# A convolution packed by channel groups, semaphores per bank, and the scan's carried state copied by VectorE instead of ScalarE

## The edit

With `CC = 32` and `CG = 4`, the convolution's 9 products with 128 x 128 diagonals become 3 steps, one for each column offset, of 4 products: 96 rows of contraction hold the three row offsets of 32 channels, and the four groups of 32 channels write to four groups of 32 output partitions. `scanned` and `wB_ready` count single banks, so that the next products of a bank wait for that bank's scan. The copy of the state leaves ScalarE's order, and VectorE makes it ahead of the two scans. Two loads wait for that copy instead of the products.

```diff
-        conv_diag = sb("conv_diag", [P, TAPS, P])
+        conv_diag = sb("conv_diag", [P, CK, CG, CC])
-        x_halo = sb("x_halo", [P, CK, NB, W])
+        x_halo = sb("x_halo", [P, CG, NB, W])
...
             def scan(y, u, j):
...
-                dve.wait_ge(seeded, K + 1)
-                dve.wait_ge(wB_ready, K + 1)
+                dve.wait_ge(wB_ready, 2 * K + 2)
+                if j < 2:
+                    wait(dve, carried, 2 * (NDG * (y - 1) + u) + j + 1)
+                    state = carry[:, u, j, :, :]
+                else:
+                    dve.wait_ge(scanned, 2 * K - 2)
+                    state = hs[:, (j - 2) % RING, :, :, TS]
+                start = wB_ps[:, j % 2, :, 0:GD * SL].rearrange("p b (d t) -> p b d t", t=SL)[:, :, :, 0]
+                nc.vector.tensor_copy(start, state).then_inc(seeded, 1)
+                dve.wait_ge(seeded, K + 1)
...
                 for i in range(HP):
-                    last = nc.vector.tensor_tensor_scan(
+                    nc.vector.tensor_tensor_scan(
...
-                        wB_ps[:, j % 2, i, 0:GD * SL], 0.0, ALU.mult, ALU.add)
-                last.then_inc(scanned, 1)
+                        wB_ps[:, j % 2, i, 0:GD * SL], 0.0, ALU.mult, ALU.add).then_inc(scanned, 1)
...
             def outer(y, v, u, j):
-                wait(pe, scanned, K - 1)
                 for i in range(HP):
+                    wait(pe, scanned, 2 * K + i - 3)
...
-                last.then_inc(wB_ready, 1)
+                    last.then_inc(wB_ready, 1)
...
-                if t < DT and tap < TAPS:
-                    if tap == 0:
-                        pe.wait_ge(halo_loaded, 32 * (DT * n + t) + 32)
+                if t < DT and step % 4 == 0 and step < 4 * CK:
+                    if step == 0:
+                        pe.wait_ge(halo_loaded, 16 * (CK + 1) * (DT * n + t) + 16 * (CK + 1))
...
-                    step = nc.tensor.matmul(row_ps[:, 0:T].rearrange("p (b w) -> p b w", w=W)[:, :, lo:hi],
-                                            conv_diag[:, CK * ky + kx, :],
-                                            x_halo[:, ky, :, lo + kx - 1:hi + kx - 1],
-                                            start=tap == 0, stop=tap == TAPS - 1)
+                    for g in range(CG):
+                        last = nc.tensor.matmul(
+                            row_ps[CC * g:CC * g + CC, 0:T].rearrange("p (b w) -> p b w", w=W)[:, :, lo:hi],
+                            conv_diag[:, kx, g, :], x_halo[:, g, :, lo + kx - 1:hi + kx - 1],
+                            start=step == 0, stop=step == 4 * (CK - 1), skip_group_check=True)
...
                     for j in range(NJ):
                         if u + 1 < NDG or more:
-                            decay(NDG * y + u + 1, (u + 1) % NDG, FPJ * j, FPJ * j + 1)
-                        seed(y, u, j)
-                        if u + 1 < NDG or more:
-                            decay(NDG * y + u + 1, (u + 1) % NDG, FPJ * j + 1, FPJ * j + FPJ)
+                            decay(NDG * y + u + 1, (u + 1) % NDG, FPJ * j, FPJ * j + FPJ)
```

More of the change, by code:

```diff
@@ L1027 @@
 TAPS = CK * CK
+CC = 32
+CG = P // CC
 NTT = 4
@@ L1070, in phase_scan @@
         y_sb = [sb(f"y_sb{v}", [P, NST, GD]) for v in range(2)]
-        conv_k = sb("conv_k", [P, DT, TAPS])
-        conv_diag = sb("conv_diag", [P, TAPS, P])
+        conv_k = sb("conv_k", [P, CK, DT * CG])
+        diag_pair = sb("diag_pair", [P, CC])
+        diag_cc = sb("diag_cc", [P, CC])
+        conv_diag = sb("conv_diag", [P, CK, CG, CC])
         conv_bias = sb("conv_bias", [P, DT])
@@ L1104, in phase_scan @@
         a_ready = sem("a_ready")
+        pad_clear = sem("pad_clear")
+        diag_ready = sem("diag_ready")
         diag_made = sem("diag_made")
@@ L1147, in phase_scan @@
             (dt_bias[:, :], columns(a["L1_conv_dt_bias"], DT)),
-        ] + [(conv_k[:, t, :], a["L1_conv_conv_w"].rearrange("a b o (t p) -> t p (a b o)", p=P)[t])
-             for t in range(DT)] + [
+        ] + [(conv_k[CC * k:CC * k + CC, :, :], a["L1_conv_conv_w"][k].rearrange("x o (t c) -> c x (o t)", c=CC))
+             for k in range(CK)] + [
             (A_log[:, :, half, :], a["L1_conv_A_log"].rearrange("(t p) n -> p t n", p=P)) for half in range(2)]
@@ L1207, in _ @@
                 sp.wait_ge(diag_made, t + 1)
-                sp.dma_start(CD[t], conv_diag[:, :, :].rearrange("p k m -> p (k m)")).then_inc(diag_kept, 16)
+                sp.dma_start(CD[t], conv_diag[:, :, :, :].rearrange("p x g m -> p (x g m)")).then_inc(diag_kept, 16)
             sp.wait_ge(diag_kept, 16 * DT)
@@ L1216, in load_halo @@
                     wait(sp, row_full, full(n - 1, "conv3"))
-                sp.dma_start(x_halo[:, :, :, :].rearrange("p k b w -> p k (b w)"),
-                             XI[t, :, bass.ds(n, CK), :]).then_inc(halo_loaded, 16)
-                sp.dma_start(conv_diag[:, :, :].rearrange("p k m -> p (k m)"), CD[t]).then_inc(halo_loaded, 16)
+                for k in reversed(range(CK)):
+                    sp.dma_start(x_halo[CC * k:CC * k + CC, :, :, :].rearrange("c g b w -> c g (b w)"),
+                                 XI[t, :, bass.ds(n + k, 1), :].rearrange("(g c) r n -> c g (r n)", c=CC)
+                                 ).then_inc(halo_loaded, 16)
+                sp.dma_start(conv_diag[:, :, :, :].rearrange("p x g m -> p (x g m)"), CD[t]).then_inc(halo_loaded, 16)
             def store_xg(n):
@@ L1264, in load_bc @@
                 wait(sp, b_stored, 32 * NSP * NSP * (y + 1))
-                wait(sp, wB_ready, TILES * (y - 1) + 1 if not isinstance(y, int) or y > 0 else 0)
+                wait(sp, seeded, TILES * (y - 1) + 1 if not isinstance(y, int) or y > 0 else 0)
                 for x in range(TAU):
@@ L1303, in row_of_tokens @@
                                 sp.wait_ge(x_stored[j], 32 * TAU * (y + 2))
-                        wait(sp, wB_ready, NJ * unit)
+                        wait(sp, seeded, NJ * unit)
                         load_x(y if u + 1 < NDG else after, (u + 1) % NDG, (u + 1) % 4)
@@ L1390, in keep_carry @@
                 j = NJ - 2 + half
-                pool.wait_ge(scanned, NJ * (NDG * y + u) + j + 1)
+                pool.wait_ge(scanned, 2 * NJ * (NDG * y + u) + 2 * j + 2)
                 nc.gpsimd.tensor_tensor(carry[:, u, half, :, :], hs[:, j % RING, :, :, TS],
@@ L1515, in _ @@
         def _(dve):
+            nc.vector.memset(conv_k[CK * CC:P, :, :], 0.0).then_inc(pad_clear, 1)
+            nc.vector.memset(x_halo[CK * CC:P, :, :, :], 0.0).then_inc(pad_clear, 1)
+            dve.wait_ge(pad_clear, 2)
             dve.wait_ge(s_ready, 1)
+            nc.vector.tensor_tensor(diag_pair[:, :], ident[:, 0:CC], ident[:, CC:2 * CC], ALU.add).then_inc(diag_ready, 1)
+            dve.wait_ge(diag_ready, 1)
+            nc.vector.tensor_tensor(diag_cc[:, :], diag_pair[:, :], ident[:, 2 * CC:3 * CC], ALU.add
+                                    ).then_inc(diag_ready, 1)
+            dve.wait_ge(diag_ready, 2)
             dve.wait_ge(s_const, 16 * NCONST)
@@ L1519, in _ @@
                 wait(dve, diag_kept, 16 * t)
-                for tap in range(TAPS):
-                    last = nc.vector.tensor_scalar(conv_diag[:, tap, :], ident[:, :], conv_k[:, t, tap:tap + 1],
-                                                   None, ALU.mult)
+                for kx in range(CK):
+                    for g in range(CG):
+                        last = nc.vector.tensor_scalar(conv_diag[:, kx, g, :], diag_cc[:, :],
+                                                       conv_k[:, kx, CG * t + g:CG * t + g + 1], None, ALU.mult)
                 last.then_inc(diag_made, 1)
@@ L1588, in _ @@
             pe.wait_ge(a_exp, 1)
-            ORDER = [(1, 1)] + [(y, x) for y in range(CK) for x in range(CK) if (y, x) != (1, 1)]
+            ORDER = [1, 0, 2]
             def outer(y, v, u, j):
@@ L1624, in contract @@
                 q = NST * (NDG * y + u) + st
-                pe.wait_ge(scanned, 2 * q + 2)
+                pe.wait_ge(scanned, 4 * q + 4)
                 wait(pe, fan_taken, q)
@@ L1638, in row_steps @@
             def row_steps(n, s):
-                t, tap = s // CONV, s % CONV
-                if t < DT and tap < TAPS:
-                    if tap == 0:
-                        pe.wait_ge(halo_loaded, 32 * (DT * n + t) + 32)
+                t, step = s // CONV, s % CONV
+                if t < DT and step % 4 == 0 and step < 4 * CK:
+                    if step == 0:
+                        pe.wait_ge(halo_loaded, 16 * (CK + 1) * (DT * n + t) + 16 * (CK + 1))
                         if t > 0:
@@ L1647, in row_steps @@
                             wait(pe, row_dve, by_dve(n - 1, "x_rest3"))
-                    ky, kx = ORDER[tap]
+                    kx = ORDER[step // 4]
                     lo, hi = max(0, 1 - kx), min(W, W + 1 - kx)
-                    step = nc.tensor.matmul(row_ps[:, 0:T].rearrange("p (b w) -> p b w", w=W)[:, :, lo:hi],
```

(16 more changed lines are left out.)

## The computation

```python
x = _layernorm(src, ln1_g, ln1_b)
x = x @ w_in + b_in                                  # 256 -> 512 channels
x = conv_general_dilated(x, conv_w, (1, 1), 'SAME',  # 3 x 3, depthwise
                         feature_group_count=Dn, ...) + conv_b
x = gelu(x).reshape(B, L, Dn)
dt_raw, Bm, Cm = split(x @ w_x, [R, R + N], axis=-1)
dt = softplus(dt_raw @ w_dt + dt_bias)
A = -exp(A_log)
def step(h, inp):
    xt, dtt, Bt, Ct = inp
    dA = exp(dtt[:, :, None] * A)
    h = dA * h + (dtt * xt)[:, :, None] * Bt[:, None, :]
    return h, einsum('bdn,bn->bd', h, Ct)
```

## Baseline

| | |
|---|---|
| median of 3 runs | 27324.57 us (27315.89 to 27339.34) |
| profiled execution, its own time | 27305.21 us |
| span of the profile | 27303.4 us |
| TensorE busy | 21728.1 us, 80% |
| VectorE busy | 20056.7 us, 73% |
| ScalarE busy | 17230.1 us, 63% |
| GpSimd busy | 9824.9 us, 36% |

### Profiler output for the unedited kernel

The page is one execution under the profiler, slowest core; times in us unless marked ns, Lnnn a source line. Parts: engine busy times, 40 slices in busy tenths (PEclk is TensorE's granted clock), DMA queues, the critical chain, the costliest instruction groups (busy, mean ns, idle before and its releaser), DMA issues. The chain is left out here.

```text
span 27303.4 us, 548101 instructions
## 1 busy us (share of the span) xinstructions
PE 21728.1 (80%) x140484; PEld 11632.0 (43%) x140484; DVE 20056.7 (73%) x24099; ACT 17230.1 (63%) x48102; POOL 9824.9 (36%) x22607
## 2 busy tenths in 40 slices
PE   8777777775888888888888888888888888887555
PEld 5455555552444444444444444444444444443333
DVE  4566666664888888888888888888888888889222
ACT  3344444344777777777777777777777777777111
POOL 0000000003444444444444444444444444444111
PEclk9888888887999999999999999999999999999777
DMA  4322222222222222222222222222222222221222
GB/s 150 98 74 72 72 74 73 72 69 56 50 51 50 51 53 51 51 53 51 50 53 51 51 53 51 51 51 51 51 52 51 51 51 51 51 51 26 77 75 74
DMA packets 4199800, 1634.23 MB, mean 60 GB/s; under 512 B 3415553, under 2 KB 3942530, under 8 KB 4196499
## 3 DMA queue, kind: packets, MB, share of 16 engines
q1 hardware_dynamic: 4196499, 1596.75, 24.7%
HBM read 1084.70 MB, written 511.12 MB: 58 GB/s over the span
## 5 line engine op out<-in xcount | busy, mean ns | idle before, releaser
L1543 DVE TENSOR_TENSOR_SCAN s_hs<-s_dA,s_wB_ps 128x480 f32<-128x480 f32 x14336 | 15464.4, 1136 | 3131.9 <-ACT s_wB_ps L1730 2701.1
L1740 ACT ACTIVATE s_dA<-s_dt_ps,s_A_sb 128x224 f32<-128x224 f32 x28672 | 11432.0, 463 | 4223.8 <-PE s_dt_ps L1618 2941.1
L1605 PE MATMUL s_wB_ps<-s_x_diag,s_b_rows 126*128 126x224 bf16 x28672 | 6955.3, 400 | 1968.3 <-DVE s_hs L1543 1818.6
L1605 PEld LDWEIGHTS s_wB_ps<-s_x_diag,s_b_rows 126*128 126x128 bf16 x28672 | 3107.3, 122 | 6140.0 <-DVE s_hs L1543 4578.0
L1618 PE MATMUL s_dt_ps<-s_dt_rows,s_pick 72*128 72x448 bf16 x14336 | 4589.4, 385 | 1005.0 <-ACT s_dA L1740 993.9
L1401 POOL TENSOR_TENSOR s_own<-s_fan,s_mask 128x224 f32<-128x224 f32 x3584 | 2257.0, 630 | 8003.7 <-ACT s_fan L1752 7996.0
L1631 PE MATMUL s_fan_ps<-s_hs,s_c_cols 128*32 128x224 f32 x57344 | 3802.0, 382 | 2.6 <-DVE s_hs L1543 2.3
L1618 PEld LDWEIGHTS s_dt_ps<-s_dt_rows,s_pick 72*128 72x128 bf16 x14336 | 1874.7, 131 | 2760.8 <-ACT s_dA L1740 2080.7
L1631 PEld LDWEIGHTS s_fan_ps<-s_hs,s_c_cols 128*32 128x32 f32 x57344 | 1690.7, 111 | 1474.0 <-issue 1045.5
L942 ACT ACTIVATE b_probs<-b_scores,b_neg_max 128x256 f32<-128x256 f32 x1568 | 722.0, 473 | 2053.4 <-DVE b_neg_max L699 2053.4
L1650 PE MATMUL s_row_ps<-s_x_halo,s_conv_diag 128*128 128x440 f32 (+1 forms) x4032 | 1941.0, 566 | 74.4 <-DMA s_conv_diag<-CD 74.4
(11 more groups left out here) (190 smaller groups left out, 21779.0 us busy)
## 6 DMA issues: line engine op xcount, KB each, us to landing
s_x_diag<-XR SPq DMA_DIRECT2D x6272, 36.0 KB
s_x_halo<-XI SPq DMA_DIRECT2D x224, 672.0 KB, 4.4
s_conv_diag<-CD SPq DMA_DIRECT2D x224, 576.0 KB, 5.5
b_k_sel<-KT SPq DMA_DIRECT2D x1568, 64.0 KB, 1.8
b_v_sel<-VN SPq DMA_DIRECT2D x1568, 64.0 KB, 2.2
DTR<-s_dts SPq DMA_DIRECT2D x1344, 56.0 KB, 3.7
XR<-s_xs SPq DMA_DIRECT2D x2352, 32.0 KB, 1.9
s_dt_rows<-DTR SPq DMA_DIRECT2D x896, 84.0 KB
```

Of the source, the lines that this page charges most:

```text
L1543: last = nc.vector.tensor_tensor_scan(hs[:, j % RING, i, :, :].rearrange("p d t -> p (d t)"), dA[u % 2][:, st, HP * half + i, :, :].rearra ...
L1605: last = nc.tensor.matmul(by_time[:, 1 + TAU * g:1 + TAU * g + TAU, :], b_rows[v][:, (NG * st + g) * PAIRS_B + p, :], x_diag[u % 2][:, :, ...
L1740: step = nc.scalar.activation(dA[u % 2][:, :, :, d, 1:SL].rearrange("n s p t -> n p s t"), dt_ps[:, f % 2, i * T // 2:(i + 1) * T // 2].re ...
```

## A guess before measuring

VectorE's chain was taken to bound the scan; tiles falling from 2.594 to 2.50 us save about 0.70 ms, convolution and leftovers 0.15 ms. 27.32 - 0.85 gives about 26.47 ms; predicted 26,450 us, between 25,950 and 26,900.

## Measured

The kernel now needs 1.5% less time.

The kernel takes 26895.04 us (median of 4 runs, 26883.78 to 26909.85) where the kernel before takes 27320.23 us beside it: a ratio of 0.9845, with a 95% interval of 0.9828 to 0.9862. That is faster by 425 us. 870 us had been forecast.

A forecast was written before the change was run, and what follows sets the result against it.

The forecast's parts named there:

- That VectorE's chain binds, and that the queue leaves it: Scan stage: VectorE's chain sets the time; moving the state copy takes ScalarE's queue out, saving 0.10 us a tile.
- the gap of 1.07 us at a change of unit: Unit change in the scan: VectorE stands 1.07 us, as ScalarE's copy comes behind decays that await the previous unit's last scan.
- The price of VectorE's own copy: Each scan tile: about 0.23 us for copying 64 columns on VectorE, plus an estimated 0.08 us waiting on that copy.
- 0.03 us a tile for waits that stay: Scan stage: VectorE's waiting left after the copy moves, put at 0.03 us in each tile.
- the mean of 0.437 us of waiting: VectorE's idle time per scan tile before the change: 3131.9 us over 7,168 tiles, 2701.1 us ending with ScalarE's copy.
- 0.15 ms more for TensorE's shorter convolution and the leftovers: Packed convolution: earlier products and ScalarE's shorter queue remove leftover waits, 0.15 ms, partly in two token rows before the scans.
- The rival of the prediction: Scan tile: copy 0.29, wait on itself 0.20, leftover 0.03 us; 0.52 instead of 0.437 us, about 27,900 us; chance of slower 0.09.

## Looking back

### Why the prediction had the direction right and twice the size

The main cause of the measured 425 us, where 870 were forecast, is the move of the carried state's copy into VectorE's order. Alone it takes the kernel from 27278.69 to 26775.81 us (ratio 0.9814), because VectorE no longer waits for a copy that stands in ScalarE's queue behind decays. It also sets a pace of 2.43 us a tile (19.44 us for a unit of 8 tiles without projections and with hardly any convolution, a quiet unit) that the other two parts of the change do not lower: with the packed convolution added the ratio is 0.9822, with the per-bank semaphores alone added 0.9872, and with both 0.9845. The parts overlap, so shares depend on the order in which they are counted: the packed convolution alone gains 361 us too. The semaphores alone were not run.

- **That VectorE's chain binds, and that the queue leaves it: right.** The 2701.1 us that VectorE had waited behind ScalarE's copy went to none, the gap of 1.07 us at a change of unit with them. The row of that gap (the scan at 14006.82 us) names TensorE's products as what ended it; the copy for that tile ended last, as the prediction had read it:

```profile
14006.46 0.23 ACT L1730 ACTIVATE s_wB_ps<-s_carry 128x64 f32<-128x64 f32 x1
```

- **The price of VectorE's own copy: right, a little high.** 0.23 us of copy and 0.08 us for the wait on it were forecast, and with 2.157 us of scans 2.467 us a tile. The copies took 0.237 us in the mean, and a quiet tile 2.430 us in all. The 37 ns less are worth 265 us over 7,168 tiles. No row of the kernel before had shown the 0.08 us; after the change the scans stood idle for 0.079 us a tile (565.9 us over 7,168).
- **0.03 us a tile for waits that stay: this term was mis-sized, and it is the largest miss.** No row had shown the 0.03 us. The waits came to 0.098 us, 703 us in all against the 215 us forecast. They are waits for TensorE's products, in the units in which ScalarE works through the GELU and the softplus. With Exp and Relu in place of the logarithm and GELU, and so without the 10 table loads of 1.283 us a row, the waits fell to 0.032 us a tile (231 us over 7,168) and the time from 26895.04 to 26372.95 us (ratios to the kernel before 0.9845 and 0.9665). The prediction had taken the mean of 0.437 us of waiting as one queue of one kind. Taking the copy out of ScalarE's order does not take ScalarE out of the chain: late decays hold up TensorE, which waits 1142.1 us for them at the spread of the step sizes, ahead of the products in its order, and the late products hold up VectorE. TensorE's clock has a part in it: 568 of the 703 us of waits fall in stretches with a granted clock of 0.50 (1.2 GHz), which fill 1531 of the 18,297 us of scans; without the table loads it is 95 of 231 us. In one such stretch TensorE had been busy for 0.71 of 2.80 us ahead of the fall, and the four products of a tile then took 1.68 us instead of 0.92. No run held the clock and left the loads, so what each of the two costs is not shown. The Trainium skill, "ScalarE: Activation LUTs", section "What ACT_TABLE_LOAD costs", gives about 1283 ns for a load and about 1380 ns more for a drain at every switch. The first agrees with this trace (1283 ns); of the second it shows nothing, as the logarithm starts at 14005.34 us, right behind its load (14004.05 us, 1.28 us long), and here the measurement decides.
- **0.15 ms more for TensorE's shorter convolution and the leftovers: wrong.** The convolution did shrink, from 1941.0 to 671 us of TensorE. With the copy on ScalarE that is worth 361 us (27287.79 to 26926.66 us by the packing alone); with the copy on VectorE it is worth nothing that the ratios without and with it show (0.9814 and 0.9822 counting tiles; 0.9872 and 0.9845 counting banks, with intervals that still overlap). Ahead of the scans it saved some 18 us: the first starts at 6538.4 us, and at 6556.2 before. Both remedies cure the same waits. Before, units with a convolution lasted 20.34 us against 18.83: the wide products stood ahead of the spread in TensorE's order, and ScalarE's decays and its copy came late.

```profile
14008.73 1.00 PE L1650 MATMUL s_row_ps<-s_x_halo,s_conv_diag 128*128 128x440 f32 x2
...
14010.29 0.58 PE L1618 MATMUL s_dt_ps<-s_dt_rows,s_pick 72*128 72x448 bf16 x2
...
14010.72 0.79 ACT L1740 ACTIVATE s_dA<-s_dt_ps,s_A_sb 128x224 f32<-128x224 f32 x2 [1.57 <-PE s_dt_ps L1618]
...
14011.81 1.16 DVE L1543 TENSOR_TENSOR_SCAN s_hs<-s_dA,s_wB_ps 128x480 f32<-128x480 f32 x1 [0.71 <-ACT s_wB_ps L1730]
```

With VectorE's pace these units have slack, and the wide convolution in them costs 19.57 against 19.43 us.

- **The semaphores per bank were not priced.** They are worth 265 us with the packed convolution and the copy on ScalarE. With the copy on VectorE and the wide convolution they cost: ratio 0.9872 against 0.9814, with intervals apart. With the packed convolution it is 0.9845 against 0.9822, not clear of noise.

The forecast's terms add up to 850 us. With 488 us more of waits, without the 150 us, and with the 265 us that the copy's lower price gives back, they come to about 477 us; 425 were measured. The direction came of the right mechanism. The size was lost by two terms that were too favourable, and a price that had been put too high gave a part of it back.

So the move of the copy, which gains by itself, is a loss in the company of the other two: with packing and banks, and the copy back on ScalarE, the kernel took 26661.46 us (ratio 0.9772). A quiet unit then lasts 18.36 us, not 19.44: there 90% of the time of ScalarE's copies lies under running scans (78% with packing but without banks), while VectorE's own copy adds 0.237 us a tile to VectorE's work. The Trainium skill, "Perfetto Trace Analysis", section "Optimizing Scalar/DVE Operations", says that with a saturated DVE it may pay to give some work to Scalar. These runs agree beside the other two parts (0.9772 with the copy on ScalarE, 0.9845 on VectorE); without them the copy on VectorE is faster (0.9814).

The rival of the prediction, 0.29 us for the copy and 0.20 us for the wait on it, did not come about: 0.237 us was the copy, and the scans' idle time behind it 0.079 us a tile (565.9 us over 7,168).

### What to carry to other kernels

Work moved from a waiting engine into the binding one is paid in every tile, also in those that did not wait; split the waiting by stretches first, as a mean of 0.437 us a tile was three different waits here. Parts of a change that cure the same wait don't add up: tried alone, packing gave 1.3% and the move 1.9%, together 1.8%. An engine that hands a job over may still sit in the chain through the order of a third. And where such a stall leaves TensorE idle, read its granted clock behind it: here it was 0.50, and four products took 1.68 us instead of 0.92.

### What the runs showed that had not been expected

The wide convolution with its 1945.3 us on TensorE cost next to nothing in VectorE's new pace, though the page has TensorE busy for 80% of the span both before and after the change. The loss by semaphores per bank with the copy on VectorE and the wide convolution lies in the busy units 7 to 15 (191.09 us a row against 188.41 with counts by tile), not in the quiet ones (19.44 and 19.43 us). No run isolates why it arises. The traces differ in ScalarE's loads of the table for the decays, counting banks first, counting tiles second:

```profile
L1735 ACT ACT_TABLE_LOAD x271 | 347.7, 1283 | 84.5 <-DVE s_hs L1551 81.6
L1736 ACT ACT_TABLE_LOAD x271 | 347.7, 1283 | 5.9 <-DVE s_hs L1551 1.2
```

With counts by bank two of the five such loads of a row begin only behind the wait for the unit's last scan, so that their 1.28 us come on top of it; with counts by tile they run ahead of it. VectorE then waits 718 us before its copies against 592, and in stretches with a granted clock of 0.50 it is 574 us against 431.
